# A decoder layer's causal mask by GpSimd selects on the exponentials, with eight more stack rows

### What does this kernel compute?

```python
B, S, D = x.shape; H = 16; hd = 16
qkv = x @ Wqkv.T + b_qkv
q, k, v = jnp.split(qkv, 3, axis=-1)          # each to (B, S, H, hd)
scores = jnp.einsum('bqhd,bkhd->bhqk', q, k) / sqrt(hd)
scores = scores + bias[None, :, None, :]      # ALiBi: slope of the head times (key - 255)
causal = jnp.tril(jnp.ones((S, S), dtype=bool))
scores = jnp.where(causal[None, None, :, :], scores, -1e9)
p = jax.nn.softmax(scores, axis=-1)
ctx = jnp.einsum('bhqk,bkhd->bqhd', p, v).reshape(B, S, D)
x = _layernorm(x + ctx @ Wout.T + b_out)
# then: x = _layernorm(x + fp8(x) @ fp8(ctx_2048)), x = _layernorm(x + ffn(x)) with ternary weights
```

### Which lines change?

The second pass loses its mask matmul. Instead, GpSimd sets the exponentials of later keys to zero in place on the two diagonal blocks of each head (`drop_future`), and the products wait for this. Exponentials of later keys could overflow, so eight more rows on both stacks add -1e9 to every pair whose key lies in a block of 32 keys that begins after the query; the rows are written once, by two broadcast DMAs on GpSimd's queue. GpSimd's other work in the loop changes places, its loop over the middle batches is written out, and `pT` is one row of slots.

```diff
-ROWS = ROW_MAX + 3
+ROW_STAIR = ROW_MAX + 3
+STEP = 32
+STAIRS = S // STEP
+ROWS = ROW_STAIR + STAIRS
...
-        pT = sb("pT", [P, P_SLOTS, TRI])
+        pT = sb("pT", [P, P_SLOTS * TRI + P])
...
+        def diagonals(i):
+
+            at = (i % P_SLOTS) * TRI
+            return pT[:, at:at + 4 * P].rearrange("p (a c) -> p a c", c=2 * P)[:, :, 0:P]
...
-            nc.gpsimd.memset(mask_kq[:], 0.0)
+            nc.gpsimd.memset(stair_q[:], 1.0)
+            nc.gpsimd.memset(stair_k[:], MASKED)
...
-            nc.gpsimd.affine_select(out=mask_kq[:], in_=mask_kq[:], compare_op=ALU.is_ge, fill=MASKED,
-                                    base=0, pattern=[[0, 2], [1, P]], channel_multiplier=-1)
...
+            step(nc.gpsimd.affine_select(out=stair_k[:], in_=stair_k[:], compare_op=ALU.is_ge, fill=0.0,
+                                         base=0, pattern=[[1, S]], channel_multiplier=-STEP))
+            nc.gpsimd.affine_select(out=stair_q[:], in_=stair_q[:], compare_op=ALU.is_gt, fill=0.0,
+                                    base=0, pattern=[[-1, S]], channel_multiplier=STEP)
+            step(nc.gpsimd.affine_select(out=stair_k[:], in_=stair_k[:], compare_op=ALU.is_gt, fill=0.0,
+                                         base=STEP, pattern=[[-1, S]], channel_multiplier=STEP))
+            for stack, stair in ((stack_q, stair_q), (stack_k, stair_k)):
+                pool.dma_start(stack[ROW_STAIR:ROWS, :].rearrange("p (a t) -> p a t", a=B * H),
+                               stair[:].unsqueeze(1).to_broadcast([STAIRS, B * H, S])).then_inc(stack_const, 16)
...
+            def drop_future(b, p):
+
+                for i in (2 * p, 2 * p + 1):
+                    pool.wait_ge(exp_done, b * H + i + 1)
+                    nc.gpsimd.affine_select(out=diagonals(i), in_=diagonals(i), compare_op=ALU.is_ge, fill=0.0,
+                                            base=0, pattern=[[0, 2], [1, P]], channel_multiplier=-1)\
+                        .then_inc(causal_done, 1)
+
             def body(b, prev, nxt):
-                if not prev:
-                    round_context(0)
-                    round_context(1)
-                if not nxt:
-                    round_context(2)
-                    round_context(3)
-                    pool.wait_ge(ld["mask"], 16)
-                    add_mask(0)
-                    add_mask(1)
-                if prev:
-                    rstds(b - 1)
+                for p in range(PAIRS):
+                    drop_future(b, p)
+                    if not prev and p in (5, 7):
+                        round_context((p - 5) // 2)
+                    if prev and p == 5:
+                        rstds(b - 1)
 
             body(0, False, True)
-            with pool.Fori(1, B - 1) as b:
+            for b in range(1, B - 1):
                 body(b, True, True)
             body(B - 1, True, False)
-            add_mask(B - 2)
+            round_context(2)
+            round_context(3)
+            pool.wait_ge(ld["mask"], 16)
+            for b in range(B - 1):
+                add_mask(b)
             rstds(B - 1)
...
-                    mm(diag(bank), ident[:], mask_kq[:], start=True, stop=False, skip_group_check=True)
                     mm(ps[:, bank, 0:S], stack_k[0:ROWS, cols(b, i, 0, P)], stack_q[0:ROWS, cols(b, i, 0, S)],
-                       start=False, stop=False, skip_group_check=True)
+                       start=True, stop=False, skip_group_check=True)
...
-                pe.wait_ge(exp_done, b * H + 4 * g + 4)
+                pe.wait_ge(causal_done, b * H + 4 * g + 4)
...
-            pe.wait_ge(stack_const, 3 * 16)
+            pe.wait_ge(stack_const, 5 * 16)
```

More of the change, by code:

```diff
@@ L90, in decoder_kernel @@
         ones_b = sb("ones_b", [3, T], BF16)
+        stair_q = sb("stair_q", [STAIRS, S], BF16)
+        stair_k = sb("stair_k", [STAIRS, S], BF16)
         ident = sb("ident", [P, P], BF16)
@@ L93, in decoder_kernel @@
         mask_qk = sb("mask_qk", [P, 2, P], BF16)
-        mask_kq = sb("mask_kq", [P, 2, P], BF16)
         qk_t = sb("qk_t", [P, 2, HALF])
@@ L162, in decoder_kernel @@
             "smax_mm", "smax_red", "mparts", "mT_mm", "mT_done", "mrows"))
-        st_mm, exp_done, pv_mm, o_copied = (sem(n) for n in (
-            "st_mm", "exp_done", "pv_mm", "o_copied"))
+        st_mm, exp_done, causal_done, pv_mm, o_copied = (sem(n) for n in (
+            "st_mm", "exp_done", "causal_done", "pv_mm", "o_copied"))
         ot_mm, rden_done, o_done, oT_mm, oT_done, y_mm, r1_done = (sem(n) for n in (
@@ L221, in unit_part, with probs @@
             return parts[:, i, j // 2, 2 * half:2 * half + 2, (j % 2) * S:(j % 2 + 1) * S]
+        def probs(i):
+            at = (i % P_SLOTS) * TRI
+            return pT[:, at:at + TRI]
+        def diagonals(i):
+            at = (i % P_SLOTS) * TRI
+            return pT[:, at:at + 4 * P].rearrange("p (a c) -> p a c", c=2 * P)[:, :, 0:P]
         def head(i):
@@ L459, in sum_weights @@
             def sum_weights(w, col):
-                nc.scalar.activation(pT[:].rearrange("p a n -> p (a n)")[:, 0:FC * D],
+                nc.scalar.activation(pT[:, 0:FC * D],
                                      w[:].rearrange("p a n -> p (a n)"), ACT.Abs,
@@ L488, in exps @@
                         wait(act, pv_mm, b * GROUPS + i // 4 - 1)
-                    nc.scalar.activation(pT[:, i % P_SLOTS, :], ps[:, BANK_ST + i % 2, 0:TRI], ACT.Exp)\
+                    nc.scalar.activation(probs(i), ps[:, BANK_ST + i % 2, 0:TRI], ACT.Exp)\
                         .then_inc(exp_done, 1)
@@ L998, in values @@
                     for j in range(4):
-                        prob = pT[:, (4 * g + j) % P_SLOTS, :]
+                        prob = probs(4 * g + j)
                         last = mm(ps[32 * j:32 * j + 32, BANK_O, o + k * P:o + S],
```

### What does the profiler show before the change?

The page is one execution under the profiler, slowest core; times in us unless marked ns, Lnnn a source line. Parts: engine busy times, 40 slices in busy tenths (PEclk is TensorE's granted clock), DMA queues, the critical chain, the costliest instruction groups (busy, mean ns, idle before and its releaser), DMA issues.

```text
span 198.9 us, 3341 instructions
## 1 busy us (share of the span) xinstructions
PE 147.8 (74%) x1128; PEld 100.7 (51%) x1128; DVE 117.5 (59%) x257; ACT 82.6 (42%) x159; POOL 71.6 (36%) x105
## 2 busy tenths in 40 slices
PE   7787907965096699998998989398753676989660
PEld 5237604443074557675876655267531464537440
DVE  0121544379627379958966896835242978666770
ACT  2274020598034344645554574110010164899233
POOL 7526000257400255001001059801007862665733
PEclk9999995899559799999999999958965599999797
DMA  5899999999999000000000000000000000000033
GB/s 181 271 142 100 179 156 349 250 188 210 171 213 172 25 2 3 2 3 2 1 1 2 2 6 2 0 0 3 0 0 0 0 0 3 0 0 2 5 104 105
DMA packets 13829, 14.21 MB, mean 71 GB/s; under 512 B 1532, under 2 KB 12860, under 8 KB 13804
## 3 DMA queue, kind: packets, MB, share of 16 engines
q1 hardware_dynamic: 11632, 12.19, 30.0%
q10 hardware_dynamic: 1816, 1.54, 4.8%
q0 software_dynamic: 368, 0.30, 1.7%
HBM read 6.39 MB, written 1.05 MB: 37 GB/s over the span
## 4 chain that ended last, share of the span: by engine, by line
PE 31%; DMA 15%; DVE 14%; issue 12%; ACT 12%; POOL 10%; SPq 3%; ACTq 1%; DVEq 0%; POOLq 0%
DMA stack_q<-negm_T 7%; PE ps L931 4%; DMA stack_k<-parts 4%; DMA wqk<-w_qk 4%; PE ps L1000 3%; PE ps L973 3%; PE ps L959 3%; PE ps L962 3%; SPq L244 3%; POOL rstd L331 3%; ACT qk_r L571 3%; PE ps L974 2%; ACT qk_t L567 2%; PE ps L1149 2%; ACT parts L554 2%
## 5 line engine op out<-in xcount | busy, mean ns | idle before, releaser
L652 DVE TENSOR_REDUCE negm<-ps 128x6 f32<-128x768 f32 x32 | 30.0, 953 | 22.3 <-PE ps L962 15.5
L489 ACT ACTIVATE pT<-ps 128x384 f32<-128x384 f32 x64 | 28.2, 488 | 26.0 <-PE ps L976 25.7
L973 PE MATMUL ps<-mask_kq,ident 128*128 128x256 bf16 x64 | 18.8, 294 | 12.7 <-DMA stack_q<-negm_T 10.3
L959 PE MATMUL ps<-mask_qk,ident 128*128 128x256 bf16 x64 | 19.1, 299 | 6.7 <-DMA stack_k<-parts 6.5
L324 POOL TENSOR_SCALAR ve<-mv 128x2 f32<-128x2 f32 (+1 forms) x13 | 4.7, 359 | 45.6 <-DVE mv L719 45.3
L921 PE MATMUL ps<-mask_qk,ident 128*128 128x256 bf16 x140 | 20.1, 297 | 0.6 <-DVE x_res L799 0.6
L962 PE MATMUL ps<-stack_k,stack_q 99*128 99x256 bf16 (+1 forms) x64 | 19.0, 297 | 0.0
L974 PE MATMUL ps<-stack_q,stack_k 102*128 102x256 bf16 (+1 forms) x64 | 18.7, 292 | 0.0
L305 POOL TENSOR_TENSOR parts<-qk_r,parts 128x512 bf16<-128x512 f32 x8 | 9.4, 1182 | 24.3 <-ACT parts L450 24.3
L931 PE MATMUL ps<-xT,wqk 128*128 128x512 f32 x32 | 16.4, 649 | 1.2 <-DMA wqk<-w_qk 1.2
L921 PEld LDWEIGHTS ps<-mask_qk,ident 128*128 128x128 bf16 x140 | 14.7, 107 | 3.9 <-issue 1.3
(11 more groups left out here) (123 smaller groups left out, 307.1 us busy)
## 6 DMA issues: line engine op xcount, KB each, us to landing
stack_q<-parts SPq DMA_DIRECT2D x24, 128.0 KB, 8.3
stack_k<-parts SPq DMA_DIRECT2D x24, 128.0 KB, 8.4
xT<-x_tr SPq DMA_DIRECT2D x2, 512.0 KB, 9.0
kv_ctx<-ctx_in ACTq DMA_DIRECT2D x1, 1024.0 KB, 19.8
x_res<-x_nat SPq DMA_DIRECT2D x1, 1024.0 KB, 10.0
y<-parts SPq DMA_DIRECT2D x3, 256.0 KB, 2.1
wfc<-w_fc SPq DMA_DIRECT2D x1, 640.0 KB, 10.1
wpj<-w_proj SPq DMA_DIRECT2D x1, 640.0 KB, 12.2
```

The lines of the kernel that those rows point to most:

```text
L489: nc.scalar.activation(pT[:, i % P_SLOTS, :], ps[:, BANK_ST + i % 2, 0:TRI], ACT.Exp)\
L652: v.tensor_reduce(negm3[:, 2 * p:2 * p + 2, :], ps[:, bank:bank + 2, 0:TRI].rearrange("p e (a k) -> p e a k", k=P), AX.X, ALU.max, negate= ...
L959: mm(diag(bank), ident[:], mask_qk[:], start=True, stop=False, skip_group_check=True)
L973: mm(diag(bank), ident[:], mask_kq[:], start=True, stop=False, skip_group_check=True)
```

### How fast was the old version?

| | us |
|---|---|
| median of 3 runs | 202.63 |
| lowest, highest | 196.42, 206.67 |
| span of the profiled execution | 198.9 |
| TensorE (PE) busy | 147.8 (74%) |
| VectorE (DVE) busy | 117.5 (59%) |
| ScalarE (ACT) busy | 82.6 (42%) |
| GpSimd (POOL) busy | 71.6 (36%) |

### What was predicted before the run?

The prediction took TensorE to bind the attention loop from 70 us on, with VectorE close behind. It summed 202.6 - 10 + 8 = about 200.5 us (gains 10; costs 3.7 and 4.5), range 192 to 210 us.

### Did it help?

Change in run time: +9.7%.

The changed kernel takes 216.53 us (median; 214.88 to 217.95) against 199.57 us for the kernel before in the same set (196.42 to 206.67): a ratio of 1.097, 95% interval 1.089 to 1.104. Executions of one kernel spread by several per cent, and the ratios leave disturbed (slow) ones out.

The account below looks back on a forecast made before the run.

Parts of the forecast that it names:

- The mask matmuls are 3.4 us a batch of a chain that TensorE binds: Attention loop: TensorE, busy 4.5 to 5 of most 5 us, binds; removing 64 matmuls of 0.21 us saves 3.4 us per batch.
- a gain of 7.5 to 8.5: Attention loop: 2 to 2.5 us for each of two middle batches, 2 for the last, 1.5 for the first's second half.
- VectorE stands close behind: Attention loop: VectorE, busy mostly 4 to 4.9 of 5 us, limits the gain to 2 to 2.5 us per middle batch.
- The selects fit into GpSimd's idle time: Attention loop: GpSimd's 16 selects a batch, about 0.5 us each, fit into its idle time.
- the 2 us forecast as a gain at the end: Loop's end: context rounding and two mask adds, holding a reciprocal root until 124.93 us, move behind the selects: about 2 us.
- The first values wait for the weight sums, +3.7 us: Start: GpSimd's weight sums until 66.9 us, then four selects, delay first values to about 69, scores to about 70: +3.7 us.
- The stair transfers, +4.5 us: Loading stage: 512 KB in 1,024 packets of 512 bytes, at 223 packets per us, cost 4 to 5 us; put at +4.5.
- a second price beside it, 14 us: Loading stage: at the rate of GpSimd's last 96 KB constant, landing 2.7 us behind the one before, 512 KB last 14 us.
- The worst case of 208 us: Strongest slower case: by packets the stair transfers take over 20 us in GpSimd's queue, giving about 208 us.
- slip of 12 us: Start, in the strongest slower case: the first scores, which started at 31.3 us, slip by 12 us.
- the loop's gain of 10 us: Attention loop and its end: gains of about 10 us in all, about 2 us of them at the end.
- 202.6 + 8: The sum's starting time of 202.6 us, with 8 us for the two costs at the start.

### Why was the prediction wrong?

The main cause of the outcome, 216.5 us instead of the 200.5 forecast, is the pair of 256 KB stair transfers (the broadcasts of the eight new stack rows) on GpSimd's queue in the loading stage. Added alone to the kernel before, the stair rows moved the first pass from 31.3 to 44.4 us and the time to a median of 219.0 us against 199.4 (the fastest executions were 211.3 and 198.7). With the two transfers cut to one head in the changed kernel and GpSimd's work kept, the first pass began at 33.9 us instead of 42.3 and the ratio to the kernel before fell from 1.097 to 1.049. Of what is left, the selects cost some 3.9 us in the attention loop (here the time from the scores of the first batch's fifth pair of heads to the last batch's output projection). The rest arose in the main between the first pass and that loop: from the one to the other it took 42.2 us with the small transfers, against 35.0 in the kernel before and 36.6 to 38.2 in three runs close to it. From 42 to 63 us the DMA engines moved only 137 to 143 GB/s there, against 171 to 213 in the kernel before; why stays open.

Point by point:

- **"The mask matmuls are 3.4 us a batch of a chain that TensorE binds": wrong, twice.** The price was read from the chain of waits, where a piece of 0.21 us covers more than one matmul's slot. With the granted clock at 1.00 the next matmul starts 0.11 to 0.12 us behind a mask matmul, so 16 of them take 1.8 us, not 3.4. And the step that failed outright is that TensorE's busy share, 4.5 to 5 of each 5 us, means that less work there shortens the loop. With the mask matmuls left out and nothing put in their place, the loop took 64.3 us against 64.4, where a gain of 7.5 to 8.5 was forecast. Recorded matmuls overlap (0.28 us long, 0.11 apart), so a busy share near 100% can hide slack.
- **"VectorE stands close behind": not the limit by itself either.** It was busy for 2.9 to 4.9 us of each 5 from 70 to 125 us, 4.0 in the mean. With its row maxima cut from 953 to 555 ns each the loop stayed at 64.9 us; with this and the mask matmuls out it took 62.7. What holds it there stays open. Two things seen are that, without the masks, TensorE waited 2.5 us instead of 1.6 for ScalarE's exponentials in the two middle batches, and that the ten matmuls of a pair behind a group of values took 1.34 us, where the twelve with masks took 1.36.
- **"The selects fit into GpSimd's idle time": the busy time fits, the order does not.** A select took 428 ns, near the 0.5 forecast, but with the selects the loop took 68.1 to 68.4 us in four kernels, and without them 64.3 to 65.0 in four others whose VectorE work was unchanged. Against the changed kernel without its selects, 2.0 of the 3.9 us are at the end: the last four selects stand behind a reciprocal root that waits for VectorE's statistics, so that the last values came at 143.0 us, right behind the selects. So the 2 us forecast as a gain at the end became a loss of 2 (from the third projection to the last, 11.8 us before and 13.8 after; the granted clock there was 0.91 before and 0.74 after, and how much of the loss is the clock's was not separated). Another 1.3 us are in the second part of the first batch, where VectorE's small operations on the row maxima took 3.4 us instead of 2.5, as the section on the hardware shows, and 0.7 in the middle batches.
- **"The first values wait for the weight sums, +3.7 us": the wait is in the trace, but it is not a term that adds.** TensorE waited 8.1 us for the first selects, and the stage from the first scores to the fifth pair's took 15.7 us, against 11.6 in the kernel before and 13.2 to 13.7 in three runs close to it. Yet with the sum replaced by a copy the kernel still took 216.2 us: the second half's row maxima, sent through full DMA engines, then came just as late. One delay covered the other.
- **"The stair transfers, +4.5 us": the right cause, sized at half or less.** The term counted 1,024 packets at the mean rate of the loading stage. The trace has 288, of 1.8 KB in the mean, and they took 152 engine-us, 9.5 us on all 16 (an estimate that spreads them evenly): 0.30 us of an engine for a KB, over three times the 0.09 of SyncE's queue. The first pass came 11.1 us later (2 of them from the first activations, which landed later in that execution). The wait was also another than the one named: not the constants' rows but the first transfers that put the parts of queries and keys on the stacks; TensorE waited 17.1 us for them instead of 6.5. The prediction had a second price beside it, 14 us, by the rate at which GpSimd's queue landed its constants; it was nearer to what was measured, and the sum did not use it.
- **The worst case of 208 us was still too mild.** Its slip of 12 us in the first pass was close to the 11.1 measured, but it let only the transfers go wrong and kept the loop's gain of 10 us. Without that gain, the prediction's own costs gave 202.6 + 8 = 211 us.

### What carries over to other kernels?

A busy share near 100% on TensorE does not show that TensorE binds: here 64 matmuls fewer left the loop at 64.3 us. Before a matmul is priced as a gain, look at the distance from its start to the next start, and ask what the engine would wait for without it; the surest test is the run with the work simply left out. In a stage where all DMA engines are full, price a new transfer by what the same queue's transfers cost in the trace, not by a mean rate over all queues, and count who queues behind it. Even this was short here: at the 54 engine-us that GpSimd's queue took for its 0.30 MB before, the added 0.53 MB come to 6 us on 16 engines, and 9.5 were measured. Work handed to an idle in-order engine takes its place behind everything that engine waits for; read the order, not the busy time.

### What did the runs show of the hardware?

The broadcast from eight partitions to eight, in GpSimd's queue, held a DMA engine for 0.30 us per KB, where SyncE's queue took 0.09, and the rate of all engines fell to 54 and 65 GB/s (100 and 179 in the same slices before) while it passed. What makes it dear (the few partitions, the 512-byte pieces, the queue) was not separated. The Trainium skill, "DMA: Bandwidth & Descriptors", section "Queues, rings and completion order", says that an engine takes its queues in turn and drains a whole packet before it switches; in keeping with it, work of the other queues stretched while these packets passed: SyncE's six transfers took 15.2 us to issue instead of 7.7, and the context's 1 MB on ScalarE's queue landed after 27.1 us instead of 19.8. The turns themselves no run here shows.

VectorE's small operations on two inputs in SBUF are held while GpSimd works. The timeline of the changed kernel, in the first batch's second half:

```profile
89.68 1.27 POOL L392 TENSOR_TENSOR kv_ctx<-kv_ctx,xT 128x512 f32<-128x512 f32 x1
...
89.99 0.99 DVE L696 TENSOR_TENSOR negm<-negm 128x8 f32<-128x8 f32 x1
91.02 0.17 DVE L699 CAST negm_p<-negm 128x16 bf16<-128x16 f32 x1
91.03 1.29 POOL L393 TENSOR_TENSOR kv_q<-kv_ctx,xT 128x512 bf16<-128x512 f32 x1
...
91.23 1.12 DVE L701 TENSOR_TENSOR negm_r<-negm,negm_p 128x16 f32<-128x16 f32 x1
92.27 1.48 POOL L400 TENSOR_SCALAR_AFFINE_SELECT pT<-pT 128x256 f32<-128x256 f32 x4
...
92.74 0.32 DVE L705 TENSOR_TENSOR negm_r<-negm_r,negm_p 128x16 f32<-128x16 f32 x1
...
93.48 0.39 PE L1012 MATMUL ps<-ident,negm_p 128*128 128x128 bf16 x2 [1.87 <-DVE negm_p L707]
```

Operations that take 0.17 us alone took 0.99 and 1.12 and ended as GpSimd's ended (90.95 and 92.32), and TensorE waited 1.9 us for the chain. The kernel before has the same meeting with the context rounding, at the same place of the first batch:

```profile
75.48 0.47 DVE L667 TENSOR_TENSOR negm<-negm 128x8 f32<-128x8 f32 x1
...
76.19 1.14 DVE L672 TENSOR_TENSOR negm_r<-negm,negm_p 128x16 f32<-128x16 f32 x1
```

What the change added is a longer hold of the first operation and 0.32 to 0.33 us, instead of 0.17, for each of the last three, which now run beside selects: 3.4 us from the first start to the last end, against 2.5 in the kernel before and 2.5 in the changed kernel without its selects. The Trainium skill, "SBUF — State Buffer", section "Who interferes with whom", says that a VectorE instruction with two SBUF inputs contends with a GpSimd instruction that reads SBUF, and that the loser waits for the whole instruction; the trace agrees with both for these two operations.
